# Eight-stage kernel: the normalisation and residual sum between stages rewritten with row covariances, ScalarE guesses for the roots and one pass per tile

## What was changed

The residual is no longer scaled `y` plus `x` with both factors. Only `y` times its root is added (`dve_sum`), and the means that it would have taken away are kept apart, one number for each row (`shifts`), and subtracted at the end. While `y` is looked at, a second operation per tile sums the products of `y` and `x` (`dve_see_tiles`). From the means, the variances and this covariance the variance of the sum's rows is worked out before the sum is made, so the statistics pass over the new `x` is gone. Each root is Exp(-0.5 Ln(v)) on ScalarE and one correction of three operations on VectorE. The scaling of a group of four tiles to `xn` is now shared: one tile by VectorE and three by ScalarE (two and two at the first stage). Three sums are placed under the wait for ScalarE's guess (six before gqa). In the last stage, the number kept apart is subtracted with each set's shift.

```diff
@@ -455,111 +457,182 @@
 Y_ROOM, X_ROOM = 192, 0
-def dve_see(M, first, n, signal, k):
+def shifts(M):
+    return M.stats[:, 480:480 + TILES]
+def products(M):
+    return M.stats[:, 384:384 + TILES]
+def dve_see_tiles(M, first, n):
     nc, dve = M.nc, M.dve
     st, _ = stats_room(M, Y_ROOM, TILES)
-    dve.wait_ge(signal, k)
+    M.wait_loaded(dve, "x")
     for t in range(first, first + n):
         nc.vector.bn_stats(st[:, t, :], M.y[:, t, :]).then_inc(dve.link(), 1)
+        dve.at_least(dve.chain, M.multiplied)
+        nc.vector.scalar_tensor_tensor(M.stats[:, 512:512 + DIM], M.y[:, t, :], 1.0, M.x[:, t, :], ALU.mult,
+                                       ALU.mult, accum_out=products(M)[:, t:t + 1]).then_inc(dve.link(), 1)
+        M.multiplied = dve.chain.made
     M.seen = first + n
-def dve_see_x(M, x):
+def dve_see(M, first, n, signal, k):
+    M.dve.wait_ge(signal, k)
+    dve_see_tiles(M, first, n)
+def dve_see_x(M):
     st, _ = stats_room(M, X_ROOM, TILES)
     for t in range(TILES):
-        M.nc.vector.bn_stats(st[:, t, :], x[:, t, :]).then_inc(M.dve.link(), 1)
-    M.seen_x = TILES
-def dve_scales(M, src, at, seen, done):
-    mean, var, rstd, room = dve_moments(M, [src[:, t, :] for t in range(TILES)], TILES, at, seen=seen)
-    dve_rsqrt(M, var, rstd, room)
-    M.dve.settle()
-    _, r = stats_room(M, at, TILES)
-    M.nc.vector.scalar_tensor_tensor(r[:, 1, :], mean, -1.0, rstd, ALU.mult, ALU.mult).then_inc(done.up(), 1)
-def act_rows_of(M, out, src, scale, shift, tiles, done):
-    for t in tiles:
-        last = M.nc.scalar.activation(out[:, t, :], src[:, t, :], ACT.Identity, bias=shift[:, t:t + 1], scale=scale[:, t:t + 1])
-        last.then_inc(done.up(), 1)
-def dve_rows_of(M, out, src, scale, shift, tiles, done):
-    for t in tiles:
-        last = M.nc.vector.tensor_scalar(out[:, t, :], src[:, t, :], scale[:, t:t + 1], shift[:, t:t + 1], ALU.mult, ALU.add)
-        last.then_inc(done.up(), 1)
-def add_up(M):
+        M.nc.vector.bn_stats(st[:, t, :], M.x[:, t, :]).then_inc(M.dve.link(), 1)
+def act_guess(M, src, out):
+    act = M.act
+    act.wait_ge(M.sig("var_out"), M.guesses)
+    M.nc.scalar.activation(out, src, ACT.Ln).then_inc(act.link(), 1)
+    act.settle()
+    M.nc.scalar.activation(out, out, ACT.Exp, scale=-0.5).then_inc(M.sig("guessed").up(), 1)
+    M.guesses += 1
+def dve_exact(M, x, y, t):
+    nc, dve = M.nc, M.dve
+    dve.wait_ge(M.sig("guessed"), M.guesses - 1)
+    nc.vector.tensor_tensor(t, x, y, ALU.mult).then_inc(dve.link(), 1)
+    dve.settle()
+    nc.vector.scalar_tensor_tensor(t, t, -0.5, y, ALU.mult, ALU.mult).then_inc(dve.link(), 1)
+    dve.settle()
+    nc.vector.scalar_tensor_tensor(y, t, 1.5, y, ALU.add, ALU.mult).then_inc(dve.link(), 1)
+def dve_sum(M, t):
+    _, r = stats_room(M, Y_ROOM, TILES)
+    M.nc.vector.scalar_tensor_tensor(M.x[:, t, :], M.y[:, t, :], r[:, 5, t:t + 1], M.x[:, t, :], ALU.mult, ALU.add).then_inc(
+        M.sig("x_sum").up(), 1)
+def between(M, added, root):
     nc, dve, act, S = M.nc, M.dve, M.act, M.sig
-    _, r = stats_room(M, Y_ROOM, TILES)
-    scale, shift = r[:, 5, :], r[:, 1, :]
+    tt, ts, stt = nc.vector.tensor_tensor, nc.vector.tensor_scalar, nc.vector.scalar_tensor_tensor
+    _, x = stats_room(M, X_ROOM, TILES)
+    tiles = lambda src: [src[:, t, :] for t in range(TILES)]
+    early = 0
+    nc.scalar.preload_act_table_set("natural_log_exp_and_others")
     M.wait_ended(dve)
     M.wait_ended(act)
-    dve_scales(M, M.y, Y_ROOM, M.seen, S("y_scaled"))
-    act.wait_ge(S("y_scaled"), 0)
-    act_rows_of(M, M.y, M.y, scale, shift, range(4, TILES), S("yn_act"))
-    dve.wait_ge(S("y_scaled"), 0)
-    dve_rows_of(M, M.y, M.y, scale, shift, range(4), S("yn_dve"))
-    M.wait_loaded(dve, "x")
-    st, _ = stats_room(M, X_ROOM, TILES)
-    for g in range(GROUPS):
-        tiles = slice(4 * g, 4 * g + 4)
-        if g:
-            dve.wait_ge(S("yn_act"), 4 * g - 1)
-        else:
-            dve.wait_ge(S("yn_dve"), 3)
-        nc.vector.tensor_tensor(M.x[:, tiles, :], M.x[:, tiles, :], M.y[:, tiles, :], ALU.add).then_inc(S("x_sum").up(), 1)
-        dve.wait_ge(S("x_sum"), g)
-        for t in range(4 * g, 4 * g + 4):
-            nc.vector.bn_stats(st[:, t, :], M.x[:, t, :]).then_inc(dve.link(), 1)
-    M.seen_x = TILES
-def normalise_x(M, root):
-    nc, dve, act, S = M.nc, M.dve, M.act, M.sig
-    tt, ts, stt = nc.vector.tensor_tensor, nc.vector.tensor_scalar, nc.vector.scalar_tensor_tensor
-    _, r = stats_room(M, X_ROOM, TILES)
-    dve_scales(M, M.x, X_ROOM, M.seen_x, S("x_scaled"))
-    scale, shift, out, done = r[:, 5, :], r[:, 1, :], M.xn, S("x_scaled")
+    if added:
+        _, y = stats_room(M, Y_ROOM, TILES)
+        dve_see_tiles(M, M.seen, TILES - M.seen)
+        dve_moments(M, tiles(M.y), TILES, Y_ROOM, done=S("var_out"), seen=TILES)
+        act_guess(M, y[:, 4, :], y[:, 5, :])
+        dve.wait_ge(S("var_out"), 0)
+        stt(y[:, 1, :], x[:, 0, :], -2.0, y[:, 0, :], ALU.mult, ALU.mult).then_inc(dve.link(), 1)
+        dve.settle()
+        stt(y[:, 2, :], products(M), 2.0 / DIM, y[:, 1, :], ALU.mult, ALU.add).then_inc(dve.link(), 1)
+        dve_exact(M, y[:, 4, :], y[:, 5, :], y[:, 3, :])
+        dve.settle()
+        stt(y[:, 3, :], y[:, 5, :], -EPS, y[:, 2, :], ALU.mult, ALU.add).then_inc(dve.link(), 1)
+        tt(y[:, 1, :], y[:, 0, :], y[:, 5, :], ALU.mult).then_inc(dve.link(), 1)
+        dve.settle()
+        tt(y[:, 3, :], y[:, 3, :], y[:, 5, :], ALU.mult).then_inc(dve.link(), 1)
+        dve.settle()
+        stt(x[:, 4, :], y[:, 3, :], 1.0, x[:, 4, :], ALU.add, ALU.add).then_inc(S("var_out").up(), 1)
+        early = 3
+        tt(x[:, 0, :], x[:, 0, :], y[:, 1, :], ALU.add).then_inc(dve.link(), 1)
+        tt(shifts(M), shifts(M), y[:, 1, :], ALU.add).then_inc(dve.link(), 1)
+        for t in range(early):
+            dve_sum(M, t)
+        dve.wait_ge(S("var_out"), 1)
+    else:
+        nc.vector.memset(shifts(M), 0.0).then_inc(dve.link(), 1)
+        dve_moments(M, tiles(M.x), TILES, X_ROOM, done=S("var_out"), seen=TILES)
+        dve.wait_ge(S("var_out"), 0)
+    act_guess(M, x[:, 4, :], x[:, 5, :])
+    dve_exact(M, x[:, 4, :], x[:, 5, :], x[:, 3, :])
+    dve.settle()
+    stt(x[:, 1, :], x[:, 0, :], -1.0, x[:, 5, :], ALU.mult, ALU.mult).then_inc(S("x_scaled").up(), 1)
+    scale, shift, out, done = x[:, 5, :], x[:, 1, :], M.xn, S("x_scaled")
     if root:
-        square, inverse = r[:, 2, :], r[:, 3, :]
+        square, inverse = x[:, 2, :], x[:, 3, :]
         room, scale2, shift2 = (M.stats[:, 400 + 32 * i:416 + 32 * i] for i in range(3))
-        stt(square, r[:, 4, :], -EPS, r[:, 5, :], ALU.add, ALU.mult).then_inc(dve.link(), 1)
-        dve.settle()
-        tt(square, square, r[:, 5, :], ALU.mult).then_inc(dve.link(), 1)
-        dve.settle()
-        ts(square, square, EPS, None, ALU.add).then_inc(dve.link(), 1)
-        dve_rsqrt(M, square, inverse, room)
-        dve.settle()
-        tt(scale2, r[:, 5, :], inverse, ALU.mult).then_inc(dve.link(), 1)
-        tt(shift2, r[:, 1, :], inverse, ALU.mult).then_inc(S("x_rooted").up(), 1)
+        stt(square, x[:, 4, :], -EPS, x[:, 5, :], ALU.add, ALU.mult).then_inc(dve.link(), 1)
+        dve.settle()
+        tt(square, square, x[:, 5, :], ALU.mult).then_inc(dve.link(), 1)
+        dve.settle()
+        ts(square, square, EPS, None, ALU.add).then_inc(S("var_out").up(), 1)
+        dve.wait_ge(S("var_out"), M.guesses)
+        act_guess(M, square, inverse)
+        if added:
+            for t in range(early, early + 3):
+                dve_sum(M, t)
+            early += 3
+        dve_exact(M, square, inverse, room)
+        dve.settle()
+        tt(scale2, x[:, 5, :], inverse, ALU.mult).then_inc(dve.link(), 1)
+        tt(shift2, x[:, 1, :], inverse, ALU.mult).then_inc(S("x_rooted").up(), 1)
         scale, shift, out, done = scale2, shift2, M.y, S("x_rooted")
+    M.by_dve = 1 if added else 2
     dve.wait_ge(done, 0)
     act.wait_ge(done, 0)
     for g in range(GROUPS):
-        tiles = range(4 * g, 4 * g + 4)
-        if g % 2:
-            act_rows_of(M, out, M.x, scale, shift, tiles, S("xn_act"))
-        else:
-            dve_rows_of(M, out, M.x, scale, shift, tiles, S("xn_dve"))
+        for k in range(4):
+            t = 4 * g + k
+            if added and t >= early:
+                dve_sum(M, t)
+            if k >= M.by_dve:
+                if added:
+                    act.wait_ge(S("x_sum"), t)
+                nc.scalar.activation(out[:, t, :], M.x[:, t, :], ACT.Identity, bias=shift[:, t:t + 1],
+                                     scale=scale[:, t:t + 1]).then_inc(S("xn_act").up(), 1)
+        for t in range(4 * g, 4 * g + M.by_dve):
+            if added:
+                dve.wait_ge(S("x_sum"), t)
+            ts(out[:, t, :], M.x[:, t, :], scale[:, t:t + 1], shift[:, t:t + 1], ALU.mult, ALU.add).then_inc(S("xn_dve").up(), 1)
     if root:
```

(52 more changed lines are left out.)

2 lines of the change are left out of this document (removed).

## The computation

```python
def _layernorm(x, axis=-1, eps=1e-05):
    m = jnp.mean(x, axis=axis, keepdims=True)
    v = jnp.var(x, axis=axis, keepdims=True)
    return (x - m) / jnp.sqrt(v + eps)

x = L0_attn_x
x = x + _layernorm(_L0_attn_ref(_layernorm(x, axis=-1), ...), axis=-1)
x = x + _layernorm(_L0_ffn_ref(_layernorm(x, axis=-1), ...), axis=-1)
...
x = x + _layernorm(_L3_ffn_ref(_layernorm(x, axis=-1), ...), axis=-1)
return x
```

## Baseline

| | us |
|---|---|
| median of 3 runs (lowest, highest) | 3815.13 (3812.38, 3821.34) |
| the profiled execution's own time | 3813.27 |
| its span | 3812.0 |
| PE busy (share) | 3127.3 (82%) |
| VectorE busy | 2696.3 (71%) |
| ScalarE busy | 2240.9 (59%) |
| GpSimd busy | 1455.2 (38%) |
| first seven stages, from the trace | 0 to about 1903 |
| the last stage | about 1903 to 3812 |

### Its profile

One profiled execution on the slowest core, in us unless ns is written; L12 is line 12 of the kernel. 1 busy time (PEld: TensorE's weight loads), 2 busy tenths in 40 slices (PEclk: granted clock), 3 DMA queues, 4 the chain that ended last, 5 costly groups with the idle time before them and its releaser, 6 DMA issues.

```text
span 3812.0 us, 102302 instructions
## 1 busy us (share of the span) xinstructions
PE 3127.3 (82%) x41325; PEld 2030.5 (53%) x41325; DVE 2696.3 (71%) x7087; ACT 2240.9 (59%) x5623; POOL 1455.2 (38%) x1443
## 2 busy tenths in 40 slices
PE   6878865727776879877579999999999999999997
PEld 5544544712333546545446666666666666666665
DVE  6466567546796555579787777777777777777773
ACT  4234442426553332258757777777777777777775
POOL 0110010335672000000066665656665666565651
PEclk9989987958987989989899999999999999999997
DMA  1000001810000000000001111111111111211110
GB/s 54 1 5 1 2 12 51 230 65 0 0 1 5 2 1 1 30 1 2 30 21 29 25 28 54 28 26 27 56 26 27 55 28 25 58 24 29 24 29 22
DMA packets 50454, 108.05 MB, mean 28 GB/s; under 512 B 7376, under 2 KB 17488, under 8 KB 48192
## 3 DMA queue, kind: packets, MB, share of 16 engines
q1 hardware_dynamic: 47456, 96.33, 9.3%
q0 software_dynamic: 2528, 5.18, 0.7%
HBM read 52.27 MB, written 5.18 MB: 15 GB/s over the span
## 4 chain that ended last, share of the span: by engine, by line
PE 45%; DVE 23%; ACT 14%; issue 5%; POOL 3%; DMA 1%; POOLq 0%; SPq 0%; DVEq 0%; ACTq 0%
PE psum L3164 5%; PE psum L3221 5%; PE psum L401 5%; PE psum L3204 4%; PE psum L3114 4%; PE psum L406 4%; PE psum L1145 4%; PE psum L1998 3%; DVE scratch L3376 2%; PE psum L1199 2%; DVE xnT L3526 2%; DVE xnT L3413 2%; POOL scratch L2609 1%; ACT L3280 1%; PE psum L3189 1%
## 5 line engine op out<-in xcount | busy, mean ns | idle before, releaser
L3566 POOL TENSOR_TENSOR scratch<-scratch 128x512 f32<-128x512 f32 x384 | 488.1, 1271 | 409.9 <-DVE scratch L3379 409.7
L406 PEld LDWEIGHTS psum<-table,scratch 128*128 128x128 f32 (+1 forms) x2284 | 281.5, 144 | 293.6 <-issue 234.7
L3221 PE MATMUL psum<-weights,scratch 128*128 128x512 f32 x768 | 413.2, 620 | 14.5 <-ACT y L3316 14.1
L406 PE MATMUL psum<-table,scratch 128*128 128x128 f32 (+1 forms) x2284 | 367.4, 282 | 44.7 <-DVE scratch L2699 11.8
L3579 POOL TENSOR_TENSOR scratch<-scratch,xnT 128x512 f32<-128x512 f32 x384 | 401.4, 1045 | 0.0
L3376 DVE TENSOR_TENSOR scratch<-psum,xnT 128x512 f32<-128x512 f32 x384 | 264.3, 688 | 146.0 <-PE psum L3221 139.2
L3350 ACT COPY scratch<-psum 128x512 f32<-128x512 f32 x384 | 225.5, 587 | 157.1 <-PE psum L406 151.0
L3316 ACT ACTIVATE y<-psum 128x512 f32<-128x512 f32 x384 | 230.8, 601 | 104.3 <-DVE scratch L3379 91.1
L3526 DVE TENSOR_REDUCE xnT<-y 128x8 f32<-128x512 f32 x384 | 253.9, 661 | 1.4
L1145 PE MATMUL psum<-scratch 32*128 32x256 f32 (+1 forms) x2560 | 179.1, 392 | 69.2 <-DVE weights L1406 20.4
L3501 DVE TENSOR_REDUCE scratch<-psum 128x4 f32<-128x256 f32 x384 | 161.1, 419 | 72.8 <-PE psum L3189 71.2
(11 more groups left out here) (538 smaller groups left out, 7725.6 us busy)
## 6 DMA issues: line engine op xcount, KB each, us to landing
scratch<-scratch SPq DMA_DIRECT2D x96, 256.0 KB, 3.2
scratch<-experts_dram SPq DMA_DIRECT2D x47, 384.0 KB, 4.3
scratch<-scratch SPq DMA_DIRECT2D x96, 128.0 KB, 3.2
weights<-layer_dram SPq DMA_DIRECT2D x6, 1357.0 KB, 9.6
weights<-layer_dram SPq DMA_DIRECT2D x6, 1356.5 KB, 7.0
scratch<-scratch SPq DMA_DIRECT2D x96, 64.0 KB, 2.9
weights<-gqa_dram SPq DMA_DIRECT2D x2, 1738.5 KB, 8.7
results_dram<-scratch SPq DMA_DIRECT2D x11, 256.0 KB, 4.0
```

The source lines that it names most:

```text
L406: return self.nc.tensor.transpose(out, src, self.c("ident")[0:k, 0:k])
L3221: mm(raw_bank(a), window(m)[:, i * P:i * P + P], weight(m, "wqkv")[:, at:at + 512], start=True, stop=True).then_inc(S("rows_made").up(), 1)
L3566: gtt(out, out, sines, ALU.add).then_inc(S("rope_sum").up(), 1)
```

## A guess before measuring

Serial VectorE and ScalarE arithmetic was taken to idle TensorE 183.0 us over seven boundaries. Savings of 48, 1 (gqa) and 3 (start), less 3.5 (products), 3 (reloads) and 0.2 (subtraction): net 45 us, predicting 3770 us, range 3756 to 3786.

## Timing with the edit

Change in run time: -0.54%.

| | us |
|---|---|
| before, median of 6 runs (lowest, highest) | 3815.52 (3812.38, 3821.34) |
| after, median of 6 runs (lowest, highest) | 3796.81 (3788.03, 3801.34) |
| ratio after to before, 95% interval | 0.9946 (0.9931, 0.9961) |
| the profiled execution after: own time, span | 3801.34, 3799.8 |

A forecast was written before the change was run, and what follows sets the result against it.

The forecast's parts named there:

- The boundary: At the last boundary, 7 us from the last statistics of y to the first turn, last turn ending about 12.6 us after.
- later groups: At a boundary, groups after the first: four sums and one scaling at VectorE's pace, 1.4 us each against 0.9 of turning.
- 48 for the boundaries: Saving at the gaps between stages: 7 boundaries x 6.8 us = 48.
- 1 for gqa: Saving of 1 us from the third root at gqa.
- 3 for the start: At the kernel's start, 3 us saved: the first scaling comes earlier and half of it goes to ScalarE.
- the 183.0 us of idle time: Between stages, TensorE was said to idle 183.0 us over seven boundaries, about 26 us each.
- The table load: ScalarE's table load, placed ahead of the wait, should be hidden but may cost a 1.3 us reload inside some stages.
- reloads inside the stages: Table reloads on ScalarE in some stages, 1.3 us each, counted as a loss of 3 us.
- The price of a product: Inside the stages, about 0.25 us a tile, hidden where VectorE waits, exposed in mamba by 3.5 us.
- the strongest way to the other side: In every stage, 1 us more for each of 112 products and 112 sums; kernel near 3840 us; chance of slower 0.02.
- The products at the stages' ends: At the last boundary, statistics and products of the last two tiles take 1.0 us, against 0.5 before.
- Any microsecond taken from that serial stretch comes off the end: Between stages, any time saved in VectorE's and ScalarE's serial arithmetic was claimed to shorten the whole kernel.

## Afterwards

### Why the kernel got faster, and why by less than half of the forecast

The kernel is faster because the arithmetic between two stages, for which TensorE waits, became shorter: the seven gaps shrank from 186.9 to 126.4 us and the start by 2.9, 63.4 us together. It is faster by only 18.7 us because the stages grew, and the largest cause that a run shows for what the forecast missed is the new product of `y` and `x` for each tile. With the products alone left out the changed kernel took 3772.75 us instead of 3796.81: they cost 24 us, 12 of them in one stage, mamba, and 9 in the gaps. What else was traced is a wait for GpSimd in linear and matmuls that ran at TensorE's lower clock.

**The boundary: right.** The forecast was 7 us from the first statistics of `y` to the first turn, and the last turn ending 12.6 us after those statistics. Measured at the last boundary: 6.8 and 11.7. The steps behind it held too: dependent 16-column operations at 0.2 us, two ScalarE operations of about 0.2 us for a guess, and later groups at the pace of VectorE's sums, 1.3 us each for 1.4 forecast. With the slower turning of eight stages (9.6 us) taken off the 63.4 us, 53.8 are gained; the forecast had 48 for the boundaries, 1 for gqa and 3 for the start, 52 in all. The start was earlier by 2.9. One reading was off without harm to the sum: the 183.0 us of idle time, taken as seven boundaries of 26 us each, are six boundaries and the kernel's start, one of them of 70 us and most of 17 to 24.

**The table load: right that it is hidden.** At the last boundary it takes 1.28 us beside the first statistics and is over before the first Ln. The Trainium skill, on the page "ScalarE: Activation LUTs", section "What ACT_TABLE_LOAD costs", gives 1283 ns for a load and 1380 ns more for a drain at every switch of set; the trace agrees on the load, and behind it shows no drain at the last boundary, where the first Ln begins 0.5 us after the load and waits for VectorE. At the kernel's start and ahead of mamba the first Ln begins right behind the load, at most 0.2 us late. The forecast had 3 us for reloads inside the stages, and there are none: the stages hold 125 loads before and 122 after, beside the eight new ones between them.

**The price of a product: this step failed.** The forecast said "products inside the stages, about 0.25 us a tile, hidden where VectorE waits, exposed in mamba by 3.5". The 0.25 held in the six other stages that have products (median 0.274 us, at most 0.36). In mamba a product took 1.28 us in the mean: seven of the sixteen took 0.27 to 0.40, and nine took up to 2.26, because each reads two operands from SBUF while GpSimd runs passes of 2.38 us one after another, and waits for such a pass to end. The sixteen held VectorE 20.5 us and the stage grew by 14.7 us. Three runs show it: without products mamba's stage fell by 12.1 us; with the products moved behind the scans, where GpSimd is idle, by 12.8; and with one operand read from PSUM, the products still inside the stage but two steps sooner, by 12.2. (In that last kernel GpSimd was idle beside eight of the twelve products, so its gain is of the place as well as of the operand. The last two of the three kernels give 4.6 and 1.6 us back in the gap behind mamba.) That the second SBUF operand is what is held, and not VectorE's load, shows where `y` was read from PSUM at the old step: four products took 0.27 us each in the middle of three GpSimd passes. The Trainium skill, on the page "SBUF — State Buffer", sections "Who interferes with whom" and "SBUF: two separate sides", has the rule by which a VectorE operation with two SBUF inputs blocks fully behind a GpSimd operation that reads SBUF; the trace agrees, 0.27 us alone and 1.90 to 2.26 us, about one pass, beside it. The forecast had even named costlier products as the strongest way to the other side, but for every stage alike, and did not ask which stage has GpSimd at work.

**The products at the stages' ends: too small a term.** The forecast counted 0.5 us for the last two tiles of one boundary, 3.5 for seven. Leaving them out made the gaps 9.1 us shorter; other stages leave more than two tiles for the end. The two terms together had 7 us where 24 were measured, 17 of the 26 us that the forecast missed. In the kernel before, the same products with their sums unused lengthened mamba by 13.0 us and the gaps by 11.0, so their price is not peculiar to the new boundary.

**"Any microsecond taken from that serial stretch comes off the end": this failed in linear.** There GpSimd makes tables that do not depend on the rows. It stands 7.5 us before its first tensor_tensor, in both kernels. Before, the rows came at 548.8 and the second table, ready at 551.5, was used at 554.2, so nothing waited; after, the rows come at 535.6, and TensorE waits 5.07 us for that table. The stage grew from 46.4 to 57.3 us, as much as the 10.7 us that the gap ahead of it lost, so linear's own boundary was gained for nothing. With one small GpSimd tensor_tensor put into the stage before, the stand moved there and linear fell to 51.5 us, with 1.4 us more in the gap ahead of it and no change in the total beyond its spread; the same operation in the kernel before left linear at 47.3. That showed both the stand and that the long boundary had hidden it.

**The low clock inside the stages: a term the forecast did not have.** TensorE was at 1.2 instead of 2.4 GHz for 309 and 308 us inside the eight stages in two traces of the kernel before, and for 382 and 351 us in two traces of the changed one. A third of the idle time between stages, where a low clock costs nothing, is gone. The same 41325 matmuls kept TensorE busy for 3127 and 3128 us before, and for 3156 and 3145 us after. In moe1 the router's 32 matmuls show it, before and after, with the granted clock of their stretch:

```profile
617.45 4.26 PE L1924 MATMUL psum<-weights,xnT 128*128 128x16 f32 x32 [0.77 <-ACT xnT L597]
```

```profile
618.00:623.00 5.00, 3.71 (x29) 3.60 (x28) 1.18 (x3) 0.00 (x0) 0.00 (x0) 0.74 0.00 0
```

```profile
608.00 6.98 PE L1997 MATMUL psum<-weights,xnT 128*128 128x16 f32 x32 [0.77 <-ACT xnT L670]
```

```profile
607.40:615.10 7.70, 6.98 (x32) 6.90 (x32) 0.08 (x1) 0.46 (x1) 0.00 (x0) 0.50 0.08 21
```

4.26 us became 6.98, 2.7 us lost at 0.50 of full speed. In gqa two traces of the same changed kernel took 420.8 and 414.1 us; matmul by matmul the distance between them arises only where their clocks differ (0.76 and 0.87 of full speed in the first 52 us, for instance), and TensorE's busy time differs by 6.8 us. In titan, split, gqa and mla the busy time of the same matmuls grew by 15.1 us from before to after, where these stages grew by 13.8. So the clock is not a small matter next to the products, but what the change itself adds by it is known only roughly, 17 to 29 us of TensorE's busy time between the traces, and the stages did not wait for all of it. Two kernels with 24 and 40 added turns in the gaps were no faster (3801.5 and 3804.99 us); they do not answer the question, since the time at low clock at the stages' starts stayed at 97 and 84 us, for 97 without them, and the router's matmuls at 6.98 us.

**What stays open.** What sets where the low stretches of the clock fall was not found. The old kernel with one 0.2 us GpSimd operation added in split had the same idle time ahead of moe1 (17.37 us), and yet a granted clock of 0.51 instead of 0.71 in the first 30 us of that stage, which put it 5.4 us behind. Moe1 took 153 and 156 us in two traces of the kernel before, and 158 to 168 in every edited or changed kernel. Of the 8.2 us from before to after, the router at low clock explains 2.7 and the slower turning 1.2; the rest lies in the stretch where experts' weights are loaded, with 2 us of it again at a lower clock, and was not traced further. Titan and split grew by 4.0 and 3.6 us in the first trace after, but by 0.9 and 1.5 in the second; the 3.5 us of the last stage were not taken apart beyond the 1.2 of its turning. Because titan, split, moe1 and gqa move by 2 to 7 us between traces of one kernel, neither totals nor these stages' lengths can judge an edit worth less than that; mamba, linear and the gaps came out alike within 1.1 us.

### What to carry to other kernels

Price a new operation where it will run, by what the other engines do then: a 128x128 VectorE product with two SBUF operands cost 0.27 us alone and 1.9 to 2.3 us when it ran into GpSimd's passes, and reading one operand from PSUM, or running it when GpSimd is idle, took the penalty away. Before taking time out of a serial stretch, list what else runs under its cover and when it is done; here GpSimd's second table was ready 2.7 us ahead of its use, and with the rows 13 us earlier that stage ended only 2.3 us earlier. Look at every stage's length and gap apart, since 63 us gained and 51 lost look like a small change in the total. Take a second trace of the unedited kernel before a stage's length is read as the work of an edit, and compare the granted clock and TensorE's busy time of the stage first: 6.7 us in gqa came with the clock alone.

### What the hardware showed that was not expected

- VectorE's statistics, with one SBUF input, took 0.27 to 0.28 us right between products held for 1.90 to 2.21 us: not every VectorE operation suffers from GpSimd. With one operand in PSUM the product took 0.27 us in the midst of such passes.
- GpSimd stood 7.0 to 7.8 us (7.04, 7.54, 7.60, 7.77) before its first tensor_tensor behind a partition_all_reduce, 230 us later or right behind it; a memset, a cast and copies in between were not held. What it does in that time the traces do not show.
- With the shorter gaps TensorE was at 1.2 instead of 2.4 GHz for longer in the first 30 us of the eight stages, 97 and 102 us instead of 69 and 65 in two traces each. The gaps are not all of it: with the old gaps and one GpSimd operation more in split it was 82. Raising the granted clock from 0.50 to 1.00 at the start of split did not shorten the stage, because the turning there is fed by VectorE and ScalarE.
